# Layer 0's finished node tiles taken through the rest of their layer inside the edge loop

**Trace summary.** One profiled execution on the slowest core, in us unless ns is written; L12 is line 12 of the kernel. 1 busy time (PEld: TensorE's weight loads), 2 busy tenths in 40 slices (PEclk: granted clock), 3 DMA queues, 4 the chain that ended last, 5 costly groups with the idle time before them and its releaser, 6 DMA issues.

```text
span 2187.0 us, 45796 instructions
## 1 busy us (share of the span) xinstructions
PE 1924.5 (88%) x11131; PEld 1179.2 (54%) x11131; DVE 1334.8 (61%) x4415; ACT 502.9 (23%) x1337; POOL 1537.6 (70%) x1646
## 2 busy tenths in 40 slices
PE   8789889888888988988778989899989999989987
PEld 5345445445445544544565656566556656656655
DVE  5666666666666666666545555656555566555655
ACT  5111121211221221121252222222222222222222
POOL 1777777777777777777207777777777777777774
PEclk9988989999998898998787888988899799898988
DMA  5333333333333333333212222222222222222222
GB/s 166 94 91 89 94 91 96 89 95 91 90 95 89 87 95 89 96 89 96 58 55 69 69 71 70 70 71 70 71 69 71 66 71 70 70 71 69 71 70 78
DMA packets 140864, 179.15 MB, mean 82 GB/s; under 512 B 59829, under 2 KB 98837, under 8 KB 140506
## 3 DMA queue, kind: packets, MB, share of 16 engines
q0 software_dynamic: 77376, 132.16, 24.7%
q1 hardware_dynamic: 63098, 42.47, 7.2%
q10 hardware_dynamic: 288, 3.21, 0.4%
HBM read 171.44 MB, written 6.14 MB: 81 GB/s over the span
## 4 chain that ended last, share of the span: by engine, by line
PE 26%; issue 21%; DMA 18%; POOL 16%; DVE 14%; DVEq 2%; SPq 1%; ACT 1%; POOLq 0%; ACTq 0%
POOL rows L524 16%; DMA rows<-h_rows,idx 14%; DVE prod L868 7%; PE ps L609 5%; PE ps L618 3%; PE ps L603 3%; DMA edge_in<-in_edge 3%; PE ps L585 3%; PE ps L599 3%; DVE prod L864 3%; DVEq L877 1%; PE ps L757 1%; PE ps L587 1%; PE ps L753 1%; PE ps L767 1%
## 5 line engine op out<-in xcount | busy, mean ns | idle before, releaser
L524 POOL DMA_INDIRECT rows<-h_rows,idx x1612 | 1531.3, 950 | 628.4 <-issue 415.7
L864 DVE TENSOR_TENSOR prod<-ps,rows 128x256 f32<-128x256 f32 x806 | 338.6, 420 | 409.6 <-DMA rows<-h_rows,idx 186.0
L868 DVE TENSOR_TENSOR prod<-ps,rows 128x288 f32<-128x288 f32 (+1 forms) x1612 | 572.8, 396 | 0.0
L538 ACT ACTIVATE hidden<-ps 128x128 f32<-128x128 f32 (+1 forms) x808 | 244.8, 329 | 1411.8 <-PE ps L585 535.2
L618 PE MATMUL ps<-sel,part 128*128 128x96 f32 (+2 forms) x2828 | 411.2, 277 | 66.1 <-DVE acc L881 44.3
L618 PEld LDWEIGHTS ps<-sel,part 128*128 128x128 f32 (+2 forms) x2828 | 358.2, 185 | 180.1 <-DVE acc L881 62.9
L603 PE MATMUL ps<-weights,hidden 128*128 128x192 f32 x1612 | 422.9, 391 | 27.0 <-DVE prod L868 24.1
L603 PEld LDWEIGHTS ps<-weights,hidden 128*128 128x128 f32 x1612 | 292.1, 215 | 168.3 <-ACT hidden L538 86.0
L609 PE MATMUL ps<-prod,whot 128*32 128x416 f32 (+1 forms) x3232 | 381.3, 548 | 0.2 <-issue 0.2
L881 DVE TENSOR_TENSOR acc<-acc,ps 128x256 f32 (+1 forms) x404 | 155.5, 385 | 276.8 <-issue 224.6
L599 PE MATMUL ps<-weights,hidden 64*128 64x224 f32 x1612 | 276.3, 420 | 16.7 <-DVE prod L868 15.9
(11 more groups left out here) (141 smaller groups left out, 879.8 us busy)
## 6 DMA issues: line engine op xcount, KB each, us to landing
edge_in<-in_edge SPq DMA_DIRECT2D x101, 256.0 KB
rows<-h_rows,idx POOLq DMA_INDIRECT x1612
edge_in<-in_edge SPq DMA_DIRECT2D x202, 20.0 KB
h_rows<-h_out SPq DMA_DIRECT2D x10, 400.0 KB, 2.9
idx<-in_src SPq DMA_DIRECT2D x202, 4.0 KB
x_rows<-in_x_rows SPq DMA_DIRECT2D x5, 400.0 KB, 3.6
attr<-in_attr ACTq DMA_DIRECT2D x1, 1616.0 KB, 10.4
out<-acc SPq DMA_DIRECT2D x4, 400.0 KB, 4.2
```

The costliest lines, as they stand in the source:

```text
L524: pool.indirect_dma_start(out=rows[:, q, h], out_offset=None, in_=h_dram[l], in_offset=bass.IndirectOffsetOnAxis(ap=idx[:, par, 2 * q + h: ...
L538: act.activation(hidden[:, q * wide:(q + 1) * wide], hid_ps[:, q * wide:(q + 1) * wide], ACT.Silu, scale=scale).then_inc(e.hidden, 1)
L864: dve.tensor_tensor(prod[:, q, :, 0:2 * S].rearrange("p h (k c) -> p h k c", k=2), w[:, :, 0:2 * S].rearrange("p h (k c) -> p h k c", k=2) ...
L868: ins_ = dve.tensor_tensor(prod[:, q, h, 2 * S:layer.pn].rearrange("p (k i c) -> p k i c", k=layer.k, i=3), spread(w[:, h, 2 * S:layer.wn] ...
```

**Starting point.**

- time, median of 3 runs: 2177.07 us (2175.81 to 2178.18)
- the profiled execution: time; span: 2188.86 us; 2187.0 us
- mean granted TensorE clock: 0.889 of full
- busy share of the span: PE, DVE, ACT, POOL: 88%, 61%, 23%, 70%
- 400 to 600 us (layer 0): PE, DVE, ACT, POOL busy; gathers: 177.45, 132.98, 40.05, 151.29 us; 160
- 1600 to 1800 us (layer 1): PE, DVE, ACT, POOL busy; gathers: 185.42, 117.29, 44.38, 149.13 us; 158
- the last store of layer 0, in the chain that ended last: 4.94 us
- DVE's idle time ahead of the adds that take an address from a register, 60 to 1055 us: 111.8 us at 177 adds

**Task.**

```python
# layer 0, for each edge
h_s, h_v = (s @ lin1_ws) * a / 8, (v @ lin1_wv) * a / sqrt(32)
w   = (silu(edge_scalars @ fc_w1 / 8) @ fc_w2) / 8
mid = products of w, h[edge_src] and edge_attr          # 96 scalars, 128 vectors of 3
agg = segment_sum(mid, edge_dst) / 4
# layer 0, for each node
pre   = self(x) + agg @ lin2                            # 96 scalars, 32 vectors
gates = sigmoid(pre_s[:, 64:96])
x = layernorm(x + concat(silu(pre_s[:, :64]), gates * pre_v))
# layer 1: linears of x for each node (x1 for the edges, s for the node itself),
# the same kind of edge sum over x1[edge_src], and a last layernorm
```

**Change tried.** Each finished tile of layer 0 is now taken through four iterations of the edge loop: second linear layer, scaling and sigmoid in the first, gate, residual and variance in the second, norm and transposes in the third, linear layers, copies and store in the last. The matmuls and transposes "ride" ahead of the edge weights of some group, the DVE and ACT pieces stand between the edge pieces, and x is not loaded again by DMA but transposed from the copy that is in SBUF. 23 of the 25 tiles are done so. Of the two others, the sums of tile 23 are formed before the last two blocks are added; the last tile (64 rows are computed of it) follows the last add, and both end after the loop in a short chain of their own. To place the pieces, the layer 0 loops of TensorE, DVE, ACT and SP are written out in full; POOL's loop is unchanged.

```diff
-        i = max(2, 1 + -(-edges_before // ITER), at[-1] + 1 if at else 2)
+        i = max(2, 1 + -(-edges_before // ITER), at[-1] + 4 if at else 2)
...
+    ahead_blocks = n_pairs - 3
...
# SP, layer 0
+                for i in range(1, n_iter - 1):
+                    body(i, (i + 1) % 2)
+                    if nodes_at(i, 6) is not None:
+                        store1(nodes_at(i, 6))
...
# ACT, end of an iteration of layer 0
+                if l == 0 and nodes_at(i, 0) is not None:
+                    gate(nodes_at(i, 0), loop_cell(0))
+                if l == 0 and nodes_at(i, 1) is not None:
+                    root(nodes_at(i, 1), n_rows)
+
+            def gate(t, c):
+                act.wait_ge(n1_scaled, t + 1)
+                act.activation(c.gates, c.pre[:, 0:96], ACT.Sigmoid).then_inc(n1_gates, 1)
+
+            def root(t, col):
+                act.wait_ge(n1_var, t + 1)
+                m = rows_of(t)
+                act.activation(std[0:m, 0, col:col + 1], stat[0:m, col, 1:2], ACT.Sqrt, bias=eps[0:m]).then_inc(n1_std, 1)
...
# TensorE, ahead of the edge weights of group q
+                if l == 0 and not general and riding:
+                    if q == 0 and nodes_at(i, 1) is not None:
+                        t = nodes_at(i, 1)
+                        x_turned(pe, t, loop_x)
+                    if q == 2 and nodes_at(i, 1) is not None:
+                        pe.wait_ge(n1_summed, nodes_at(i, 1) + 1)
+                    if q == 3 and nodes_at(i, 2) is not None:
+                        turn(pe, nodes_at(i, 2), loop_cell(0), *loop_turned)
+                    if q == 1 and nodes_at(i, 3) is not None:
+                        t = nodes_at(i, 3)
+                        pe.wait_ge(n1_copied, t + 1)
+                        linear(pe, t, loop_cell(0), *loop_lin)
+                    if q == 3 and nodes_at(i, 3) is not None:
+                        pe.wait_ge(n1_out, nodes_at(i, 3) + 1)
...
+        def x_turned(pe, t, o):
+            m = rows_of(t)
+            x = slice(t % NB * P, t % NB * P + m)
+            pe.transpose(o[0][0:m], xs[:, t // NB, x], ident[0:S, 0:S])
+            pe.transpose(o[1][0:m], xv[:, t // NB, x], ident[0:96, 0:96]).then_inc(n1_xrow, 1)
...
+            for m in range(2):                                    # turn
+                pe.transpose(v[:, m, 0:r], c.zz_v[m], ident[0:r, 0:r])
+            pe.transpose(s[:, 0:r], c.zz_s, ident[0:r, 0:r]).then_inc(n1_turned, 1)
...
+            pe.matmul(s, c.ts, lin1s[:], start=True, stop=True)   # linear
+            pe.matmul(v, c.tv[:, 0], lin1v[0:96, 0:192], start=True, stop=False)
+            pe.matmul(v, c.tv[:, 1], lin1v[0:96, 192:384], start=False, stop=True).then_inc(n1_lin, 1)
...
# DVE, between the edge pieces of an iteration
+                    if l == 0 and slot == 0 and nodes_at(i, 1) is not None:
+                        t = nodes_at(i, 1)
+                        dve.wait_ge(n1_gates, t + 1)
+                        x_added(dve, t, cell, loop_x, step)
+                        dve.sem_inc(n1_summed, 1)
+                        variance(dve, cell, n_rows, step).then_inc(n1_var, 1)
+                    if l == 0 and slot == 0 and nodes_at(i, 2) is not None:
+                        t = nodes_at(i, 2)
+                        dve.wait_ge(n1_std, t + 1)
+                        normed(dve, t, cell, n_rows, step)
...
+                    if l == 0 and slot == 1 and nodes_at(i, 2) is not None:
+                        t = nodes_at(i, 2)
+                        dve.wait_ge(n1_turned, t + 1)
+                        dve.tensor_copy(cell.ts, loop_turned[0])
+                        dve.tensor_copy(cell.tv, loop_turned[1].rearrange("p (m n) -> p m n", m=2)).then_inc(
+                            n1_copied, 1)
+                    if l == 0 and slot == 0 and nodes_at(i, 3) is not None:
+                        t = nodes_at(i, 3)
+                        s, v = loop_lin
+                        wait(dve, n1_stored[t % 2], 16 * (t // 2))
+                        based(dve, t, t, cell, s[:, S:2 * S], v[:, 96:192]).then_inc(n1_base, 1)
+                        h = loop_cell(t).h
+                        dve.tensor_copy(h[:, 0:S], s[:, 0:S])
+                        dve.tensor_copy(h[:, S:D], v[:, 0:96]).then_inc(n1_out, 1)
...
+        def x_added(dve, n, c, x, step):
+            step(gated(dve, c, c.y))                              # two multiplies
+            dve.wait_ge(n1_xrow, n + 1)
+            dve.tensor_tensor(c.y[:, 0:S], c.y[:, 0:S], x[0][0:c.m], ALU.add)
+            step(dve.tensor_tensor(c.y[:, S:D], c.y[:, S:D], x[1][0:c.m], ALU.add))
...
+        def normed(dve, t, c, col, step):
+            m = c.m
+            step(dve.reciprocal(std[0:m, 1, col:col + 1], std[0:m, 0, col:col + 1]))
+            step(dve.tensor_scalar(c.y, c.y, stat[0:m, col, 0:1], std[0:m, 1, col:col + 1], ALU.subtract, ALU.mult))
+            a = [row_scale(coef, t, m) for m in range(2)]
+            for m in range(2):
+                dve.tensor_scalar(c.zz_s[:, S * m:S * m + S], c.y[:, 0:S], a[m], None, ALU.mult)
+                ins_ = dve.tensor_scalar(c.zz_v[m], c.y[:, S:D], a[m], None, ALU.mult)
+            ins_.then_inc(n1_x1, 1)
...
# before the last two blocks
+                if ahead:
+                    pe.wait_ge(e.added, ahead_blocks)
+                    if l == 0:
+                        node_in(pe, early, *late_in(0))
...
# POOL, before layer 1's gathers
-            pool.wait_ge(n1_stored[0], 16 * (n_steps - n_steps // 2))
-            pool.wait_ge(n1_stored[1], 16 * (n_steps // 2))
+            for p in range(2):
+                wait(pool, n1_stored[p], 16 * ((early + 1 - p) // 2))
+                wait(pool, g_stored[p], 16 * ((early + 1 - p) // 2))
+            wait(pool, late_stored, 16 * n_late)
```

More of the change, by code:

```diff
@@ L105, in node_iterations @@
     at = []
-    for t in range(n_rows // P):
-        edges_before = -(-(t + 1) * P * n_edges // n_nodes) + 2 * ITER
-        i = max(2, 1 + -(-edges_before // ITER), at[-1] + 1 if at else 2)
-        if i > n_iter - 2:
+    for t in range(n_rows):
+        edges_before = -(-(t + 1) * P * n_edges // n_nodes) + BLOCK
+        i = max(2, 1 + -(-edges_before // ITER), at[-1] + 4 if at else 2)
+        if i + 3 > n_iter - 1:
             break
@@ L278, in gnn_kernel @@
         n0_stored = [sem(f"n0_stored{p}") for p in range(2)]
-        n1_x_rows = [sem(f"n1_x_rows{p}") for p in range(2)]
+        near_ready = sem("near_ready")
+        cells_cleared = sem("cells_cleared")
         n1_tile = sem("n1_tile")
+        n1_xrow = sem("n1_xrow")
         n1_scaled = sem("n1_scaled")
         n1_gates = sem("n1_gates")
+        n1_gated = sem("n1_gated")
         n1_summed = sem("n1_summed")
@@ L289, in gnn_kernel @@
         n1_copied = sem("n1_copied")
+        n1_copied_act = sem("n1_copied_act")
         n1_lin = sem("n1_lin")
[L291 to L295, removed]
-        n1_stored = [sem(f"n1_stored{p}") for p in range(2)]
+        n1_out = sem("n1_out")
+        n1_out_act = sem("n1_out_act")
+        n1_base = sem("n1_base")
+        n1_stored = [sem(f"n1_stored{p}") for p in range(2)]
+        late_stored = sem("late_stored")
+        g_scaled = sem("g_scaled")
+        g_gates = sem("g_gates")
+        g_var = sem("g_var")
+        g_std = sem("g_std")
+        g_out = sem("g_out")
+        g_stored = [sem(f"g_stored{p}") for p in range(2)]
         zero_ready = sem("zero_ready")
@@ L508, in edge_loads @@
                 return
[L509 to L512, removed]
+            if l == 0:
[3 more added lines that the diff above has]
+                        store1(nodes_at(i, 6))
+            else:
+                body(1, 0)
+                with sp.Fori(2, n_iter - 2, 2) as i:
+                    body(i, 1)
+                    body(i + 1, 0)
             hold(sp, e.mixed, n_iter - 1)
             features(n_iter - 1)
+            if l == 0:
+                for t in range(early):
+                    if node_at[t] + 6 >= n_iter - 1:
+                        store1(t)
         def edge_gathers(pool, l):
@@ L559, in edge_silu, with late_in, late_turned, late_lin @@
                 silu(0, q)
-            looped(act, n_iter - 1, body)
+            if l == 0:
+                for i in range(n_iter - 1):
+                    body(i)
+            else:
+                looped(act, n_iter - 1, body)
             evict(2 * n_iter - 3, 1)
             evict(2 * n_iter - 2, 0)
+            act.activation(tiny[:], zero[:], ACT.Sqrt if l else ACT.Sigmoid).then_inc(table_asked, 1)
             evict(2 * n_iter - 1, 1)
+            if l == 1:
+                return
+            act.wait_ge(g_scaled, 1)
+            if early:
+                act.activation(gate_in, gate_in, ACT.Sigmoid).then_inc(g_gates, 1)
+            for t in range(early, n_rows):
+                gate(t, own_cell(t))
+            for t in range(early, n_rows):
+                root(t, t)
```

(213 more changed lines are left out.)

314 lines of the change are left out of this document (127 added, 187 removed).

**Forecast.** POOL's gathers were taken to bound layer 0's loop, with POOL idle between the layers. 2177 - 54 (between layers) - 2 (end and layer 1's node work) + 25 (loop cost) = 2146 us, range 2120 to 2177.

**Effect.** Run time went down by 2.5%.

The changed kernel takes 2123.3 us (median of 4 runs, 2121.49 to 2125.09) against 2177.62 us: a ratio of 0.975, 95% interval 0.9733 to 0.9767. That is 54 us less; 31 us were forecast, and the time lies inside the forecast range. The profiled execution took 2123.45 us, its span is 2121.6 us.

What follows compares the result with a forecast made beforehand.

Steps and rivals of the forecast that it cites:

- the stretch between the layers: Between layer 0's last gather and layer 1's first, POOL idle 88.17 us: an estimated 34 us left, 54 us saved.
- What bounds the loop: Layer 0's edge loop: POOL is the limit, 0.95 us a gather plus 0.3 us of issue, 10 us an iteration.
- The wait for the end of the edges: Between the layers: the last blocks end about 13 us behind the last gather.
- the sums with x's transposes: Between the layers: the last tile's sums, 5 us.
- the small DVE operations: Between the layers: some 16 for two tiles at 0.2 to 0.36 us, 5 us.
- Transposes and linears for the two late tiles: Between the layers: 0.35 to 0.4 us each, 3 us.
- copies and semaphores: Between the layers: 3 us.
- The store: At the end of the stretch between the layers: 4.94 us.
- The cost in the loop: Layer 0's loop: the moved work of 23 tiles costs about 1.1 us a tile, 25 us in all.
- busy shares: Layer 0's loop: moved work brings TensorE to about 95%, DVE to 75 to 80%, about 90% with register pauses.
- Loops written out, without register arithmetic, as a relief: Layer 0's loop: loops without register arithmetic soften part of the 25 us cost; no separate size given.
- The end of the kernel: Kernel's end and layer 1's shorter node work: about 2 us more saved.

**Why the prediction was right on the stretch between the layers and wrong on the loop.**

**The main cause.** The kernel became 54 us faster because the stretch without gathers between the two layers shrank from 88 to 89 us to 31.5 us. That alone takes out 56 to 58 us. Everything else sums to a few microseconds: the end of the kernel is 5.3 us shorter, layer 1's gathers take the same 1007 to 1008 us, and layer 0's edge loop is 2 to 10 us longer, depending on which profile of the old kernel it is compared with.

**What bounds the loop (right).** The prediction took POOL as the limit of layer 0's edge loop, 0.95 us for a gather and 0.30 us of pause. 806 gathers at 1.25 us, 805 intervals, are 1006 us; the loops took 1008 and 1015 us in two profiles of the old kernel and 1017.7 us in the changed one. So at most about 12 us of any slowdown by the moved work could be in the changed loop at all.

**The stretch between the layers (right in size, two terms off that partly cancel).** Forecast were 34 us from the last gather to the first; measured are 31.5 us from start to start. The wait for the end of the edges was sized at 13 us, and the last tile's sums began 12.3 us behind the last gather's start; the sums with x's transposes were sized at 5 us and took 4.4; the small DVE operations, sized at 5 us, took 4.5 us up to the first transpose. Transposes and linears for the two late tiles at 3 us and copies and semaphores at 3 us took 8.1 us together: 6.5 us from the first transpose to the last copy (1082.2 to 1088.7 us), as the second tile follows the first on TensorE and each step waits for a copy, and 1.6 us for that copy and what lies around the store. The store was taken over at 4.94 us from one of 400 KB, and the last small one took 2.2 us.

**The cost in the loop (the step that failed).** What the moved work (gate, residual, norm, transposes, linears and copies of 23 finished tiles, now done between the edge work) costs layer 0's loop was sized at 25 us, 1.1 us a tile. The loop with the moved work took 2.6 us more than the same kernel with that work left out (1017.7 and 1015.1 us between first and last gather; by the medians, 2123.3 and 2122.6 us, no difference that these runs resolve). Two readings were behind the error.

First, the 31.0 us that POOL's waits put down to DVE in the old kernel were read as 1.4 us lost per tile. They were 86 waits, and each contains the pause of 0.30 us that comes between any two gathers: 31.0 - 86 x 0.30 = 5.2 us. In a second profile of the old kernel the same line gave 23.8 us in 78 waits, the longest 0.3 us, in a loop 2 us above the floor. So POOL lost some 0.2 us a tile to DVE in the one profile and next to nothing in the other, and there was little to extrapolate from.

Second, lengths of instructions were added to busy shares, which were then taken as near full. The lengths were sized right: summed by groups of instructions, 2.8 us of TensorE and 4.6 us of DVE a tile, forecast about 3 and 5, and four table loads of 1.28 us each. But instructions overlap. Of 990 us of the loop, DVE was busy for 659 us with the moved work left out and for 730 us with it, 3.1 us a tile more, which is 74% and not 75 to 80%; TensorE for 884 and 897 us, which is 91% and not 95%, at a granted clock of 0.94 in place of 0.89. And the work took the place of waiting: DVE's waits ahead of its products fell from 180.8 to 109.0 us, TensorE's for the edge features from 61.2 to 19.6 us. That reads as both engines having waited at POOL's pace. Rows are gathered up to one iteration ahead, so a delay of a microsecond or two in one iteration can be made up before POOL notices; that is read from the order of the program and was not tested, and the loss of 2.6 us over 23 tiles fits it. How much of the small cost is this room, and how much the higher clock that came with the work, was not separated. The page "Perfetto Trace Analysis" of the Trainium skill says under "Optimization Strategy" that where the most-contended engine changes between regimes of a kernel, interleaving the regimes may help. The trace agrees: in the loop POOL is the limit and DVE waits, between the layers POOL is idle and DVE, TensorE and ScalarE work in turn.

That this room is bounded was measured. With the moved work done twice on TensorE and nearly all of it on DVE, the loop grew by 13.8 us more, though the granted clock was 0.98, the kernel took 2144.5 us, and the two waits named above were down to 44.0 and 7.1 us. Of the 25 us by which its loop exceeds the cadence, 18 lie in 21 delays of 0.4 to 2.4 us each.

**Loops written out, without register arithmetic, as a relief (wrong).** The prediction expected them to soften a part of the cost. The old kernel with its layer 0 loops written out and nothing moved took 2182.25 us against 2180.24 us, a ratio of 1.0009 (0.9995 to 1.0022). Writing the loops out saved no time in this loop, which waits for gathers.

**The end of the kernel (small, under-sized).** About 2 us were expected for the end and layer 1's node work; from the last gather to the end of the span it is 21.1 us against 26.3 and 26.5 us. In layer 1 too the sums of the next-to-last tile are taken before the last two blocks are added, and the last tile is computed with 64 rows; which of the two saves how much was not tried.

**What stays open.** Between 2.6 us (against the same kernel without the work) and 9.6 us (against the second, quicker profile of the old kernel) the exact cost of the moved work is not settled: loops of one and the same kernel differ by 7 us from execution to execution. A part of that came with TensorE's clock: in four loops without the moved work five gathers came over 2 us late, 2.4 to 3.0 us each, all within 7 us after 10 us at a granted clock of 0.50 to 0.60, and the quickest loop (1008.1 us) has none of them. With the other stretches as profiled, the medians give an estimate of 1010 to 1013 us for the old loop and 1017 us for the changed one, with the moved work and without it; so 4 to 7 us may belong to another part of the change; which one stays open. Whether TensorE or DVE is first to run out of room was not tried.

**What to carry to other kernels.**

Work that stands between two phases, with the limiting engine idle, is worth its full length when it can be moved under a phase that another engine limits; size its cost from what the waits of the helping engines leave, not by adding busy shares. Before reading a wait of the limiting engine as a loss, take off the pause that it makes anyway, and compare the phase with count times cadence (here 805 x 1.25 us): what exceeds that is all there is to lose or win. Sum an engine's waits over all that they are put down to before comparing two kernels: written-out loops alone took DVE's waits for gathered rows from 65.7 to 20.7 us, and the time was the same. The room is used up quickly: the first dose of moved work (instructions of 2.8 us on TensorE and 4.6 us on DVE per tile) cost 2.6 us in all, a second one on the same two engines 13.8 us.

**What the runs showed of the hardware that was not expected.**

TensorE was granted more of its clock the more of the moved work ran in the loop. From 60 us to the end of the loop, one execution each, the mean grant was 0.89 to 0.92 in four loops without the moved work (5355 to 5418 matmuls in the profile from 60 to 1050 us), 0.94 with it (5609) and 0.98 with it done twice (5764). A mean below 1 is a mix of the two levels, 2.4 and 1.2 GHz. The Trainium skill, "TensorE: Matmul & The Clock Gate", section "What's actually happening", says that the throttled state is the default and that activity releases it; the order of these loops agrees.

ScalarE changed its function table four times a tile, 118 us in the loop, and the kernel with all of the moved work left out was quicker by 0.7 us only. Its timeline in the changed kernel shows how a load can be hidden: the table that the edge work needs is loaded as soon as the sigmoid is done, ahead of the wait for TensorE, and the next activation still waits 0.19 us for its input.

```profile
412.51 0.28 ACT L601 ACTIVATE h_out<-h_out 128x96 f32<-128x96 f32 x1
412.81 1.28 ACT L576 ACT_TABLE_LOAD   x1
414.28 0.45 ACT L576 ACTIVATE hidden<-ps 128x128 f32<-128x128 f32 x2 [0.19 <-PE ps L670]
```

The Trainium skill, "ScalarE activation tables: per-element evaluation and per-set limits", section "What a function is on this engine", puts functions of different sets one load of 1283 ns apart; the trace agrees, with 1283 ns for the mean of all 92 loads.
